# Order of TensorE's work in the state block: chunk 0 of the state sums ahead of the rotation's second pass, the pass split around chunk 1

## The edit

TensorE's program in the state block is reordered. `TURNED[c]` is the number of turns of the second pass that are done before chunk `c`. Before, all 16 stood ahead of chunk 0; now none does, turns 0 to 7 stand between chunks 0 and 1, and turns 8 to 15 between chunks 1 and 2. ScalarE still copies all 32 turned tiles ahead of its splits; its line is only written so that the count stays 32.

```diff
-TURNED = (16, 16, 16, 16)
+TURNED = (0, 8, 16, 16)
...
-            for n in range(PHI + TURNED[0]):
+            for n in range(PHI + PHI):
                 turned(n)
```

## What the kernel has to compute

```python
dA_log = jnp.log(dA)
l = jnp.arange(L, dtype=jnp.float32)
V = jnp.exp(dA_log[:, :, None] * l)
K = 2.0 * jnp.einsum('chn,hnl->chl', Ct, V).real
...
x = jax.nn.silu(x_gate) * x_up
x = fwht(x * SU_dp) / SCALE
x = x @ W_down.T * (Wscale_dp * SCALE)
```

## The kernel as it stood

| what | value |
|---|---|
| time, median of 3 runs (lowest to highest) | 502.59 us (498.96 to 502.64) |
| profiled execution, its own time | 499.8 us |
| its span, slowest core | 498.3 us |
| PE, DVE, ACT, POOL busy | 80%, 67%, 50%, 35% |
| share of the chain that ended last: PE, DVE, issue, DMA | 42%, 18%, 8%, 7% |
| second pass of the rotation, PE | starts 44.57 us |
| last copies of the state block start | 94.94 us |
| first work of the layer block, DVE | 97.81 us |

### Profiler output for the unedited kernel

The page is one execution under the profiler, slowest core; times in us unless marked ns, Lnnn a source line. Parts: engine busy times, 40 slices in busy tenths (PEclk is TensorE's granted clock), DMA queues, the critical chain, the costliest instruction groups (busy, mean ns, idle before and its releaser), DMA issues.

```text
span 498.3 us, 11455 instructions; the slowest of 8 cores (487.4 to 498.3 us)
## 1 busy us (share of the span) xinstructions
PE 398.1 (80%) x4082; PEld 314.2 (63%) x4082; DVE 335.4 (67%) x728; ACT 248.9 (50%) x404; POOL 175.1 (35%) x171
## 2 busy tenths in 40 slices
PE   0944926336867889789879888979989999999997
PEld 0311325314745677667767776868868888888886
DVE  3899943666777979898898988444557566653010
ACT  1431660155845567888888777331156565552000
POOL 0799770004262345568487466250000000000000
PEclk9985975555978899999999999999999999999999
DMA  6989980062041263556653681570001344210000
GB/s 153 326 254 242 293 317 5 5 177 94 1 159 69 75 237 107 170 129 188 157 195 86 206 212 24 84 219 4 1 0 44 110 150 166 86 44 12 22 22 33
DMA packets 20920, 60.78 MB, mean 122 GB/s; under 512 B 3744, under 2 KB 9728, under 8 KB 18176
## 3 DMA queue, kind: packets, MB, share of 16 engines
q1 hardware_dynamic: 20864, 60.04, 40.2%
HBM read 50.48 MB, written 9.56 MB: 120 GB/s over the span
## 4 chain that ended last, share of the span: by engine, by line
PE 42%; DVE 18%; issue 8%; DMA 7%; ACT 3%; POOL 2%; DVEq 0%; SPq 0%; ACTq 0%; POOLq 0%
PE m_pi L735 11%; PE m_nb L735 10%; PE m_pg L735 10%; DMA m_rs<-scratch_rs 3%; DVE m_dec L1239 3%; DVE m_dec L1245 3%; PE m_py L735 3%; PE m_pt L735 2%; DMA m_dec<-scratch_decay 2%; DVE m_dec L1248 2%; PE m_py L819 2%; DVE m_xt L1231 2%; DMA scratch_rs<-m_sd 1%; POOL m_yg L1571 1%; DVE m_sd L1262 1%
## 5 line engine op out<-in xcount | busy, mean ns | idle before, releaser
L735 PE MATMUL m_pi<-m_xsp,w_hi 128*128 128x257 f16 x576 | 102.9, 283 | 3.5 <-ACT m_zs L1024 2.1
L735 PE MATMUL m_pi<-m_xsp,w_lo 128*128 128x257 f16 x288 | 81.5, 283 | 0.0
L735 PEld LDWEIGHTS m_pi<-m_xsp,w_hi 128*128 128x128 f16 x576 | 55.0, 101 | 17.9 <-issue 7.9
L235 PE MATMUL s_rot<-s_wd_in,s_had 128*128 128x512 f32 x64 | 34.2, 671 | 27.5 <-DMA s_wd_in<-scratch_turned 13.8
L448 POOL TENSOR_TENSOR w_lo<-w_st,w_hi 128x1024 f16<-128x1024 f32 x18 | 39.1, 2178 | 40.3 <-ACT w_st L443 40.3
L735 PE MATMUL m_nb<-m_xsp,w_hi 128*128 128x257 f16 x256 | 44.1, 273 | 1.2 <-ACT m_xs L1191 1.1
L735 PE MATMUL m_pg<-m_xsp,w_hi 128*128 128x257 f16 x256 | 44.1, 273 | 0.0
L235 PEld LDWEIGHTS s_rot<-s_wd_in,s_had 128*128 128x128 f32 x64 | 11.1, 208 | 49.8 <-issue 49.8
L819 PE MATMUL m_py<-m_dec,m_xt 128*64 128x257 f32 x128 | 22.0, 407 | 23.3 <-DVE m_dec L1248 23.3
L1239 DVE TENSOR_TENSOR_SCAN m_dec<-m_dec,m_nb 128x257 f32<-128x257 f32 x64 | 38.6, 666 | 0.0
L1518 DVE SCALAR_TENSOR_TENSOR m_xs<-m_pg,m_acc,m_xs 128x257 f32<-128x257 f32 x32 | 15.5, 485 | 32.9 <-PE m_pg L735 29.8
(11 more groups left out here) (327 smaller groups left out, 1064.7 us busy)
## 6 DMA issues: line engine op xcount, KB each, us to landing
m_dec<-scratch_decay SPq DMA_DIRECT2D x16, 772.0 KB, 5.9
w_st<-in_W_in SPq DMA_DIRECT2D x9, 1024.0 KB, 8.4
w_st<-in_W_ug SPq DMA_DIRECT2D x16, 512.0 KB, 5.6
s_wd_in<-in_W_down SPq DMA_DIRECT2D x4, 1024.0 KB, 12.8
scratch_turned<-s_wd_out SPq DMA_DIRECT2D x16, 256.0 KB, 6.1
s_wd_in<-scratch_turned SPq DMA_DIRECT2D x4, 1024.0 KB, 12.3
scratch_w_down<-s_wd_out SPq DMA_DIRECT2D x4, 1024.0 KB, 13.0
m_o_st<-in_W_out SPq DMA_DIRECT2D x8, 512.0 KB, 7.2
```

The costliest lines, as they stand in the source:

```text
L235: nc.tensor.matmul(rot[n % 2][:, :], matrix[:, :], wd_in[:, n, :], start=True, stop=True).then_inc(rotated, 1)
L735: ins = nc.tensor.matmul(dst, lhs, rhs, start=start and k == first and m == 0, stop=end and k == stop - 1 and m == 2)
```

## Expected

The prediction took TensorE's instruction supply, not its arithmetic, to bound the stretch. Later start 3.3, hidden gaps -4.2 and -1.1, chunk 0's gap -2.5, clock +1.7 and +1.0 gave about -2 us: 500.5 us, range 495.5 to 506.5.

## On the chip

Change in run time: +0.95%.

The kernel became slower: 504.04 us median of ten runs (502.18 to 507.21) against 499.74 us for the kernel before (497.20 to 519.85, ten runs). The ratio is 1.0095, with a 95% interval of 1.0061 to 1.0129, so about 4.7 us. Timed once more, beside other kernels, the ratio was 1.0071 (1.0033 to 1.0110).

What follows compares the result with a forecast made beforehand.

Steps and rivals of the forecast that it cites:

- The stretch that decides: State block, second pass and four chunks: TensorE's instruction supply sets the end, and the layer block follows the last copies.
- Chunk 0 waits for its u product, 3.3 us: Start of TensorE's stretch: chunk 0 waits for its last u product, ending at 47.82 us, so starts 3.3 us later.
- The turns hide the gaps ahead of chunks 1 and 2, 4.2 and 1.1 us: Ahead of chunks 1 and 2: eight turns each let instructions arrive, hiding idle gaps of 4.18 and 1.11 us.
- Chunk 0's gap gets 2.5 us shorter, away from the full DMA queues: Chunk 0: avoids the full DMA queues of 62 to 68 us, shortening its 4.77 us gap by an estimated 2.5 us.
- The clock must rise once more, 1.7 us, and chunk 0 runs at 0.50, 1 us: Split pass and chunk 0: a few turns at half clock cost 1.7 us, chunk 0 at 0.50 costs 1 us.
- The late stores and splits end just ahead of the last chunk: W_in splits on ScalarE and GpSimd, last w_down store: start 15 to 20 us later, end just ahead of last chunk.
- The rival that the forecast named: Second halves of the pass at half clock throughout, late stores and splits ending after the sums: some 8 us, giving 508 us.
- The forecast's -1.8 us: Sum over TensorE's stretch in the state block: 3.3 - 4.2 - 1.1 - 2.5 + 1.7 + 1.0 = -1.8 us.

## Looking back

### Why the prediction was wrong

The forecast was 500.5 us, 2 us faster than the time then known; the kernel is 4.7 us slower than before. The stretch that decides was the right one (on core 2, the slowest in both traces, the layer block begins 5.08 us later and takes no longer), but its sum missed a term and mis-sized two.

The main cause of the measured outcome is this: with chunk 0 put ahead of the second pass, TensorE starts 4.4 us later in the median core (47.8 against 43.4 us), and the gaps which the turns hide do not pay for it, because the gap inside chunk 1 grows from 2.14 to 7.19 us on core 2, as the loads of W_in now run there. With chunk 0 ahead and the pass left whole the kernel took 1.0088 times the time of before (1.0032 to 1.0144); with the pass split and no chunk ahead, 0.9972 (0.9935 to 1.0010). With the change as it is, but the W_in loads issued ahead of the pass, it took 1.0049 (1.0016 to 1.0082) instead of 1.0095 (1.0061 to 1.0129; the two intervals overlap), and the state block ended 4.8 us earlier.

- **"Chunk 0 waits for its u product, 3.3 us": mis-sized.** The u product is the last one of the table `u` that DVE makes for that chunk. On core 2 it cost 2.4 us (46.98 against 44.57), as the product was ready 1.0 us earlier in the trace of after. But core 2 is one of the cores where the reload lands late. In the trace of before the second pass starts, on the reload, between 41.5 and 45.2 us over the cores, whereas in the trace of after chunk 0 starts, on the u product, between 46.3 and 48.2 us. The price is 4.4 us in the median core, and a start that was set by data is now set by DVE.
- **"The turns hide the gaps ahead of chunks 1 and 2, 4.2 and 1.1 us": right.** Neither is in the trace any more.
- **"Chunk 0's gap gets 2.5 us shorter, away from the full DMA queues": wrong.** It was 5.16 us instead of 4.77 on core 2, and 4.3 instead of 4.1 us in the median core. The reload of the rotated tiles keeps the DMA engines full until 53 us (they were busy 0.98 of the time from 47 to 53 us), so chunk 0 left one full stretch for another.
- **"The clock must rise once more, 1.7 us, and chunk 0 runs at 0.50, 1 us": right on core 2, too much for the median core.** The pass in halves took 9.53 + 9.52 us on core 2 against 17.13 us whole, 1.9 us more, but only 0.6 us more in the median core; chunk 0 without its gap took 0.7 us more on core 2. TensorE was granted 0.50 from 57 to 60 us and 1.00 from 61 us. The page "TensorE: Matmul & The Clock Gate" of the Trainium skill, section "What's actually happening", gives two states of the clock, 1.2 and 2.4 GHz, and this trace agrees: these two stretches stand at 0.50 and 1.00.
- **The failed step: the sum had no term for chunk 1's own gap.** It grew from 2.14 to 7.19 us on core 2, +5.05 us, and was 4.62 to 7.49 us over the eight cores. The full DMA queues were taken for something that stays at 62 to 68 us and is left behind. The loads of W_in that help to fill them hang on turn 3 of the second pass, so they moved along with it and met chunk 1. In the run with these loads issued ahead of the pass the gap was 2.97 us on the slowest core, chunk 1 took 5.2 us instead of 10.3, and the block ended 4.8 us earlier (4.3 us in a second pair of traces).
- **"The late stores and splits end just ahead of the last chunk": mis-sized, at no cost.** They came 25 us later and not 15 to 20 (GpSimd's splits began at 89.86 us instead of 65.27), and ended at 98.3 us, inside the sums of the last chunk, but still ahead of the last copies at 100.0. The rival that the forecast named, halves of the pass at half clock throughout and late stores, 8 us together, is not what made the kernel slower: the clock stood at 1.00 from 61 us, and over most of the second half too (0.96 from 80 to 86 us).

By stages, on core 2 and from the weight loads of both traces: start +2.4 us, pass +1.9, chunk 0 +1.1 (9.08 against 7.97), chunk 1 +0.7 (11.18 against 10.47, the gap gone at its start and the longer one inside), chunk 2 -0.9, chunk 3 -0.2. That is 5.0 us, against 5.08 by which the last copies are later. The forecast's -1.8 us comes to the same once its terms are mended: 0.9 us less for the start, 2.9 us more for chunk 0's gap and 5.05 us for the term that was missing give 5.3 us.

The measured time lies inside the forecast's range of 495.5 to 506.5 us and within 1% of the kernel before, which had been given a chance of 0.65. With a missing term of 5 us in the sum, that is luck and not the mechanism.

What stays open: how the 4.7 us of the time divide between late start and late instructions. Each experiment took one away and let the gaps regroup, and taking away either one nearly removed the loss. With the W_in loads early the loss left over is small but not settled: the ratio was 1.0049 (1.0016 to 1.0082), while the median span of a die's four cores, at a granted clock above 0.90, was on average 1.4 us above that of the kernel before in one set of rounds (standard error 0.5) and 0.1 us below it in the other (0.9).

### What to carry to other kernels

A stretch of many short instructions (here the trace records 256 products and as many weight loads in a chunk) can be bound by the arrival of its instructions. Long instructions in between do hide a refill (the gaps of 4.18 and 1.11 us went), but whatever transfer they release moves with them, so ask where that transfer will lie when the next refill is due. And a wait that moves from a transfer to a fixed computation should be priced over all cores, not on the slowest one of one trace.

### What the runs showed of the hardware

TensorE's gaps are short where the DMA engines are idle when the next instructions are due, and long where they are full: 1.1 to 2.1 us with idle DMA engines (the kernel before, from 77 to 82 us), 2.97 us where the instruction packet moved in a lull (share 0.39 over 2 us, W_in loads early), and 7.19 and 8.39 us at a share of 0.98 (the change, and the pass split with no chunk ahead). The share alone does not set the size: with chunk 0 ahead of the whole pass the gap in chunk 1 was 4.28 us at a share of 1.01. In the kernel before the instruction queue moved one packet of 0.02 MB for each of its gaps. The turns hide one such refill and not the next: in the changed kernel TensorE goes through 249 weight loads from 54.73 to 67.9 us without a gap, about two bursts' worth, and then waits 7.19 us. "Runtime: NRT & Kernel Launch" of the Trainium skill, section "Instruction fetch mechanics", says that an engine's instructions are refilled in blocks of 16 KiB, or 256 instructions, over a DMA queue of the sequencer's own. The traces agree with the size (a chunk is 512 instructions, and the bursts between two gaps in the kernel before are of about 256); they do not agree that crossing a block is "mostly hidden": seven gaps of 1.1 to 4.8 us stand in the four chunks of the kernel before. "DMA: Bandwidth & Descriptors", section "Queues, rings and completion order", has each DMA engine take turns between queue rows a packet at a time. The late packet at 72 us fits with that, but no run here separates a wait at the DMA engine from slow memory.
